# A decoder kernel: the cross-attention's context transposed, its first query weights split and its row statistics taken inside the last steps of the state-space layer

## The edit

The stage `transpose_context` is gone. Its work, the statistics of the layernorm and the split of the four first query weight tiles go into the last half group of `mamba_layer`: the context blocks are loaded into the convolution's buffers from step 3 on, blocks 0 and 1 are turned and split in step 6, 2 and 3 in step 7, 4 to 7 behind it. A row's statistics follow its addition to `X`. In `cross_attention` GpSimd instead of VectorE makes the lo part of the first key and value weights and turns `fill`; `keep` is turned ahead of the first softmax. To carry results over the join, `Held` allocates the context, one weight pair, the raw weights and the statistics once for all stages, which use them in place of tiles of their own.

```diff
...
-        mamba_layer(nc, t, X, ident)
-        with ExitStack() as kept:
-            ctx_hi = kept.enter_context(nc.sbuf_tensor("ctx_hi", [P, KT, T], F32R))
-            ctx_lo = kept.enter_context(nc.sbuf_tensor("ctx_lo", [P, KT, T], F32R))
-            cross_attention(nc, t, X, ident, ctx_hi, ctx_lo, layer=0)
-            quantised_linear(nc, t, X, ident, layer=0)
-            self_attention(nc, t, X, ident)
-            cross_attention(nc, t, X, ident, ctx_hi, ctx_lo, layer=1)
-        quantised_linear(nc, t, X, ident, layer=1, out=out)
+        held = Held(nc, whole, B, KT, T, D)
+        mamba_layer(nc, t, X, ident, held)
+        cross_attention(nc, t, X, ident, held, layer=0)
+        quantised_linear(nc, t, X, ident, held, layer=0)
+        self_attention(nc, t, X, ident, held)
+        cross_attention(nc, t, X, ident, held, layer=1)
+        quantised_linear(nc, t, X, ident, held, layer=1, out=out)
+class Held:
+    def __init__(self, nc, whole, B, KT, T, D):
+        def sb(name, shape, dt=F32):
+            return whole.enter_context(nc.sbuf_tensor(name, shape, dt))
+        self.ctx_hi, self.ctx_lo = (sb("held_" + n, [P, KT, T], F32R) for n in ("ctx_hi", "ctx_lo"))
+        self.wide_hi, self.wide_lo = (sb("held_" + n, [P, KT, D], F32R) for n in ("wide_hi", "wide_lo"))
+        self.raw_a = sb("held_raw_a", [P, KT, D])
+        self.raw_kv = sb("held_raw_kv", [P, 2, D])
+        self.mv = sb("held_mv", [P, B, 2])
+        self.rstd = sb("held_rstd", [P, B])
...
-def transpose_context(nc, ctx, ident, hi, lo, norm, load):
-    B, S, D = ctx.shape
-    KT = D // P
-    held, sb, ps, sem = scope(nc)
-    with held:
-        rows = sb("ct_rows", [P, B, D])
-        bank = [ps(f"ct_bank{i}", [P, KT, P]) for i in range(B)]
-        loaded, turned, hi_done, lo_done = (sem(f"ct_{n}") for n in ("loaded", "turned", "hi", "lo"))
-        with nc.Block() as block:
-            @block.sync
-            def _(sp):
-                sp.dma_start(rows[:], ctx.rearrange("b t d -> t b d")).then_inc(loaded, 16)
-                load(sp)
-            @block.gpsimd
-            def _(pool):
-                norm.factors(pool)
-            @block.tensor
-            def _(pe):
-                pe.wait_ge(loaded, 16)
-                for b in range(B):
-                    for kt in range(KT):
-                        last = nc.tensor.transpose(bank[b][:, kt, :], rows[:, b, kt * P:(kt + 1) * P], ident[:])
-                    last.then_inc(turned, 1)
-            @block.scalar
-            def _(act):
-                for b in range(B):
-                    act.wait_ge(turned, b + 1)
-                    nc.scalar.activation(hi[:, :, b * P:(b + 1) * P], bank[b][:], ACT.Copy).then_inc(hi_done, 1)
-            @block.vector
-            def _(dve):
-                norm.statistics(dve)
-                for b in range(B):
-                    dve.wait_ge(hi_done, b + 1)
-                    nc.vector.tensor_tensor(lo[:, :, b * P:(b + 1) * P], bank[b][:],
-                                            hi[:, :, b * P:(b + 1) * P].bitcast(F32), ALU.subtract).then_inc(lo_done, 1)
...
+        self.known = known
+        self.stats = sb(tag + "stats", [P, B * 6]) if stats is None and not known else stats
+        self.mv, self.power, self.rstd = held.mv, held.power, held.rstd
...
-        if layer == 0:
-            transpose_context(nc, t["ctx_4096"], ident, ctx_hi, ctx_lo, norm, lambda sp: load_qkv(sp, 0))
...
+        made = KT if layer == 0 else 0
...
+        first_pieces = [(m - made, m, 0) for m in range(made, NQKV)]
...
+                if layer == 0:
+                    for count, m, buffer in first_pieces:
+                        hi, lo, _ = piece(m, buffer)
+                        pool.wait_ge(s_whi, count + 1)
+                        nc.gpsimd.tensor_tensor(lo, source(m, buffer), hi.bitcast(F32), ALU.subtract).then_inc(s_wlo, 1)
+                    pool.wait_ge(s_const, 16 * NCONST)
+                    nc.gpsimd.tensor_scalar(fill[:], fill[:], 0.0, NEG_WHERE, ALU.is_equal, ALU.mult).then_inc(s_prep, 1)
...
+                        if isinstance(n, int) and n == 0:
+                            nc.vector.tensor_scalar(keep[:], keep[:], 0.0, SCALE, ALU.not_equal, ALU.mult).then_inc(s_prep, 1)
+                            dve.wait_ge(s_prep, 2)
...
-                split_weights(first_pieces)
+                    split_weights(first_pieces)
                 norm.rows(dve)
                 dve.wait_ge(s_const, 16 * NCONST)
-                if layer == 0:
-                    nc.vector.tensor_scalar(keep[:], keep[:], 0.0, SCALE, ALU.not_equal, ALU.mult).then_inc(s_prep, 1)
-                    nc.vector.tensor_scalar(fill[:], fill[:], 0.0, NEG_WHERE, ALU.is_equal, ALU.mult).then_inc(s_prep, 1)
-                    dve.wait_ge(s_prep, 2)
...
-        h_hi, h_lo = (sb("mb_" + n, [P, KT, T], F32R) for n in ("h_hi", "h_lo"))
+        h_hi, h_lo = held.ctx_hi, held.ctx_lo
...
+        ct_rows = [conv[:, 4 * i:4 * i + 4, :].rearrange("p b t -> p (b t)") for i in range(2)]
+        ct_rows += [padded[:].rearrange("p b t -> p (b t)")[:, i * D:(i + 1) * D] for i in range(2)]
+        stats = sb("mb_stats", [P, B, 6])
...
+        ct_banks = [ps_x[0][:], ps_x[1][:]] * 3 + [ps_s[:, 4 * i:4 * i + 4, :].rearrange("p h t -> p (h t)") for i in range(2)]
...
+                def load_context(c):
+                    if c >= 4:
+                        sp.wait_ge(s_ctT, c - 3)
+                    sp.dma_start(ct_rows[c % 4], t["ctx_4096"][c]).then_inc(s_ct[c % 4], 16)
+                def load_next(b):
+                    if b == 3:
+                        sp.wait_ge(s_act, 2 * G * NT)
+                    if b < 5:
+                        for c in (2 * b - 6, 2 * b - 5):
+                            load_context(c)
+                    if b < 7:
+                        return
+                    sp.wait_ge(s_wT, G * NW)
+                    for dst, name, n in ((held.raw_a[:], "wq", D), (held.raw_kv[:, 0].rearrange("p (c d) -> p c d", d=P), "wk", P),
+                                         (held.raw_kv[:, 1].rearrange("p (c d) -> p c d", d=P), "wv", P)):
+                        sp.dma_start(dst, t["L0_xattn_" + name].rearrange("(c p) f -> p c f", p=P)[:, :, 0:n]).then_inc(s_rawq, 16)
...
+                            if last and hf and b >= 3:
+                                load_next(b)
...
+                def row_factor(b):
+                    pool.wait_ge(s_mv, b + 1)
+                    nc.gpsimd.tensor_scalar(held.rstd[:, b:b + 1], held.mv[:, b, 1:2], 1.0, LN_EPS, ALU.mult, ALU.add).then_inc(s_rpow, 1)
+                    pool.wait_ge(s_rpow, b + 1)
+                    nc.gpsimd.tensor_tensor(held.rstd[:, b:b + 1], held.rstd[:, b:b + 1], power[:], ALU.pow).then_inc(s_rstd, 1)
...
+                def turn_context(b):
+                    pe.wait_ge(s_ct[b % 4], 16 * (b // 4 + 1))
+                    if b == 0:
+                        pe.wait_ge(s_gate, 2 * G * B)
+                    elif b >= 6:
+                        pe.wait_ge(s_neg, 2 * G * B)
+                    elif b >= 2:
+                        pe.wait_ge(s_ctlo, b - 1)
+                    for c in range(KT):
+                        last = nc.tensor.transpose(ct_banks[b][:, c * P:(c + 1) * P], ct_rows[b % 4][:, c * P:(c + 1) * P], ident[:])
+                    last.then_inc(s_ctT, 1)
...
+                        if last_of_all and b >= 6:
+                            turn_context(2 * b - 12)
+                            turn_context(2 * b - 11)
...
+                squares_of_tokens(G - 1, B - 1)
                 output(2 * G * B - 1, B - 1)
-                squares_of_tokens(G - 1, B - 1)
+                for b in range(4, B):
+                    turn_context(b)
...
+                            for c in (2 * b - 12, 2 * b - 11):
+                                take_context(c)
+                            for c in (2 * b - 12, 2 * b - 11):
+                                take_query_weights(c)
+                def take_context(b):
+                    act.wait_ge(s_ctT, b + 1)
+                    nc.scalar.activation(held.ctx_hi[:, :, b * P:(b + 1) * P], ct_banks[b].rearrange("p (c t) -> p c t", t=P),
+                                         ACT.Copy).then_inc(s_cthi, 1)
+                def take_query_weights(c):
+                    act.wait_ge(s_rawq, 48)
+                    act.wait_ge(s_gx, 2 * G * B)
+                    nc.scalar.activation(held.wide_hi[:, c], held.raw_a[:, c], ACT.Copy).then_inc(s_qhi, 1)
...
+                def row_statistics(b):
+                    dve.wait_ge(s_added, (G - 1) * B + b + 1)
+                    nc.vector.bn_stats(stats[:, b, :], X[:, b, :]).then_inc(s_stats, 1)
+                    dve.wait_ge(s_stats, b + 1)
+                    nc.vector.bn_aggr(held.mv[:, b, :], stats[:, b, :]).then_inc(s_mv, 1)
+                def split_context(b):
+                    dve.wait_ge(s_cthi, b + 1)
```

(143 more changed lines are left out.)

1 line of the change is left out of this document (added).

## The program it belongs to

```python
# state-space layer: ... gated output, RMS of each group, out projection, added to the residual
h = layernorm(x)
q = h @ wq;  k = ctx_4096 @ wk;  v = ctx_4096 @ wv     # 512 -> 4096, 1024, 1024
q, k = rope(q), rope(k)
s = where(mask == 0, NEG, q @ k.T * SCALE)
x = x + softmax(s) @ v @ wo
```

## Where the time went without the edit

| | |
|---|---|
| time, median of 3 (us) | 3519.34 (3515.56 to 3519.84) |
| profiled execution (us) | 3513.51 |
| its span (us) | 3511.7 |
| busy share of the span: TensorE, VectorE, ScalarE, GpSimd | 92%, 69%, 56%, 22% |
| share of the DMA engines | 11.0% |

### Profiler output for the unedited kernel

The page is one execution under the profiler, slowest core; times in us unless marked ns, Lnnn a source line. Parts: engine busy times, 40 slices in busy tenths (PEclk is TensorE's granted clock), DMA queues, the critical chain, the costliest instruction groups (busy, mean ns, idle before and its releaser), DMA issues. The chain is left out here.

```text
span 3511.7 us, 60075 instructions
## 1 busy us (share of the span) xinstructions
PE 3248.0 (92%) x20044; PEld 2735.2 (78%) x20044; DVE 2436.7 (69%) x4298; ACT 1965.3 (56%) x4210; POOL 758.9 (22%) x805
## 2 busy tenths in 40 slices
PE   5799999999999999999699999996799799999995
PEld 4688878888877888888578888885577588888884
DVE  5577777777777777777667767777666466666665
ACT  5476767767676776767544444442466344444441
POOL 3112121211112121111223333322110122222221
PEclk8899999999999999999899999997899799999998
DMA  2211111011111101111110110000100100001101
GB/s 69 63 40 39 40 40 34 25 43 40 40 40 40 34 25 43 40 39 40 55 46 31 47 33 31 31 13 7 49 0 0 51 31 31 31 32 32 42 1 45
DMA packets 112297, 123.96 MB, mean 35 GB/s; under 512 B 10261, under 2 KB 68010, under 8 KB 111994
## 3 DMA queue, kind: packets, MB, share of 16 engines
q1 hardware_dynamic: 111994, 120.04, 11.0%
HBM read 113.72 MB, written 6.29 MB: 34 GB/s over the span
## 5 line engine op out<-in xcount | busy, mean ns | idle before, releaser
L2021 DVE SCALAR_TENSOR_TENSOR mb_conv<-mb_padded,mb_conv_w,mb_conv 128x512 f32<-128x512 f32 x480 | 372.8, 779 | 102.9 <-ACT mb_conv L1858 61.1
L1588 POOL TENSOR_TENSOR mb_squares<-mb_squares 128x256 f32<-128x256 f32 x128 | 136.5, 1066 | 1209.9 <-ACT mb_squares L1909 1209.9
L210 PE MATMUL mb_ps_x<-mb_h_hi,mb_wg_hi 128*128 128x256 f32 x1024 | 300.1, 293 | 12.5 <-ACT mb_gate L1888 12.5
L212 PE MATMUL mb_ps_x<-mb_h_hi,mb_wg_lo 128*128 128x256 f32 x1024 | 287.7, 281 | 0.0
L211 PE MATMUL mb_ps_x<-mb_h_lo,mb_wg_hi 128*128 128x256 f32 x1024 | 287.6, 281 | 0.0
L210 PE MATMUL mb_ps_x<-mb_h_hi,mb_wx_hi 128*128 128x512 f32 x640 | 267.5, 418 | 2.6 <-ACT mb_conv L1858 1.1
L802 ACT ACTIVATE xa_probs<-xa_masked,xa_negmax 128x128 f32<-128x128 f32 x512 | 199.5, 391 | 115.8 <-DVE xa_negmax L923 115.8
L795 ACT ACTIVATE xa_o_hi<-xa_ps_o 128x512 fp32r<-128x512 f32 x128 | 76.5, 598 | 329.5 <-PE xa_ps_o L212 329.5
L212 PE MATMUL mb_ps_x<-mb_h_hi,mb_wx_lo 128*128 128x512 f32 x640 | 254.6, 398 | 0.0
L211 PE MATMUL mb_ps_x<-mb_h_lo,mb_wx_hi 128*128 128x512 f32 x640 | 253.1, 395 | 0.0
L210 PE MATMUL xa_ps_qkv<-xa_wq_hi,xa_q_hi 128*128 128x512 f32 x512 | 204.4, 399 | 14.2 <-DVE xa_v_lo L885 7.9
(11 more groups left out here) (382 smaller groups left out, 9389.6 us busy)
## 6 DMA issues: line engine op xcount, KB each, us to landing
mb_raw_x<-L_attn_in_proj_w SPq DMA_DIRECT2D x80, 256.0 KB, 2.7
mb_raw_g<-L_attn_in_proj_w SPq DMA_DIRECT2D x64, 256.0 KB, 2.7
mb_raw_o<-L_attn_out_proj_w SPq DMA_DIRECT2D x64, 256.0 KB, 3.1
xa_raw_a<-L_xattn_wq SPq DMA_DIRECT2D x8, 1024.0 KB
xa_raw_a<-L_xattn_wo SPq DMA_DIRECT2D x8, 1024.0 KB, 5.1
xa_raw_a<-L_xattn_Wq SPq DMA_DIRECT2D x8, 1024.0 KB
xa_raw_a<-L_xattn_Wo SPq DMA_DIRECT2D x8, 1024.0 KB, 5.3
mb_segment<-mb_sum_rows SPq DMA_DIRECT2D x256, 8.0 KB
```

The costliest lines, as they stand in the source:

```text
L210: nc.tensor.matmul(dst, a_hi, b_hi, start=first, stop=False)
L212: return nc.tensor.matmul(dst, a_lo, b_hi, start=False, stop=last)
L1588: nc.gpsimd.tensor_tensor(squares[:, 0:2, :], squares[:, 0:2, :], squares[:, 2:4, :], ALU.add).then_inc(s_pair, 1)
L2021: nc.vector.scalar_tensor_tensor(out=conv[:, part, :], in0=padded[:, part, j:j + P], scalar=taps[j], in1=conv[:, part, :], op0=ALU.mult, o ...
```

## Timing with the edit

New time over old: 0.9972, so close to no change.

The changed kernel takes 3507.97 us (median of 6, 3506.79 to 3511.43) against 3519.20 us for the kernel before (median of 6). The medians are 11.2 us apart. The means of the same executions, 3508.63 and 3518.47 us, are 9.8 us apart, and their ratio is 0.9972, with a 95% interval of 0.9962 to 0.9982. Over all 26 executions of the kernel before the median is 3517.66 us, 9.7 us above that of the change. The profiled execution of the changed kernel took 3508.05 us with a span of 3506.3 us.

A forecast was written before the change was run, and what follows sets the result against it. No throughput bounds the join, but one chain in which engines hand work on. 20.5 us of stage plus 0.7 of mask work less 9.4 of longer tail gives 11.8 us less: 3507.5 us expected, between 3499 and 3515.

The forecast's parts named there:

- the whole context stage falls away: At the join: the next stage begins with the normed rows at once, so 20.5 us go.
- it is more than the load's wait: At the join: the 20.5 us hold statistics, the wait for the context, its turning, a barrier and the weight splits.
- the work comes back in the tail nearly at full price: End of the state-space layer: moved VectorE work makes it end 2.1 + 9.8 - 2.5 = 9.4 us later.
- the term ahead of it: Before the last gating, in step 6: one row's statistics and two context blocks add 2.1 us.
- the hole ahead of the last output but one: VectorE's 4.98 us wait in the tail: takes no new work, which stands behind that output in program order.
- a mask operation leaves VectorE: Ahead of the first rotation: of two mask operations, fill's, 0.7 us, leaves VectorE for good.
- The sum: Whole join: 20.5 + 0.7 - 9.4 = 11.8 us less.
- it would end slower: Tail: nothing overlaps (14.6 us), small segment loads queue (up to 11.9): 26.5 against 21.2 us, about 3525 us; slower 0.04.

## Looking back

### Why the prediction came out near, and which of its steps missed

**The measured cause.** The change makes the kernel 0.28% faster (9.8 us by the means of the executions, 11.2 by the medians), because waits of VectorE are gone, and not because it has less work. From the last convolution of the state-space layer to the first normed row of the cross-attention VectorE is busy for 63.0 us before and 63.6 us after, and idle for 32.7 us before and 23.8 after. That is 8.9 us less waiting, 6.4 of it waits of the context stage that went with the stage, and 2.5 of it waits in the layer's last steps that moved work now fills. The row starts 8.3 us earlier. The same tiles shared with nothing moved gave 1.0001 of the time before, so the places of the tiles are not the cause.

**That the whole context stage falls away: right.** The prediction put 20.5 us on it, from the stage's first statistics to the first normed row. In the trace after, that row follows the layer's last operation by the 1.26 us of one barrier.

**That it is more than the load's wait: right.** The stage waited for 2 MB of context, and hiding only that looks like the cheap part of the change. With the rows loaded ahead and the stage otherwise kept, the kernel took 0.9988 of the time before, some 4 us less, of the 9.8 by the same measure; that kernel also loads its first weights later and waits 2.75 us for them. By the lines of the timelines, the rest lies in the second barrier and VectorE's waits for ScalarE around it, in the 2.5 us of waiting for the last output, which work now fills, and in the first key and value weights, which GpSimd splits now; these were not tried one by one.

**That the work comes back in the tail nearly at full price: right in kind, mis-sized.** The tail is the end of the state-space layer, from that convolution to the layer's last operation. Its growth was put at 9.4 us (2.1 before the last gating, 7.3 behind it); it is 12.2 us, from 73.9 us to 86.1. Behind the last gating it measured 7.7 us. The step that failed is the term ahead of it: 4.5 us instead of 2.1. The prediction counted there only what step 6 adds, one row's statistics and two context blocks. But the statistics of three more rows come in steps 3 to 5, each behind the addition of its row, and it left them out. Between the two traces the gatings of steps 4 to 7 shift by 0.6, 0.1, 1.6 and 2.1 us each against the one before: the 2.1 us of step 6 are as forecast, the other steps' some 2.2 us were put at nothing. In step 4 VectorE had been waiting, and that hid the row of that step; in step 5 it had not. Of step 5's 1.6 us the row's statistics are only 0.85. Another 0.54 us are the split of the gated output, which took 1.22 us in place of 0.68, since in the later order it started behind an operation of GpSimd instead of ahead of it; the lines are at the end. With the statistics put back to the head of the cross-attention the last gating came 3.0 us earlier, the layer's end 7.1 us earlier, and the stage was 7.5 us longer, with the same 0.9972 of the time before. Single traces differ, but not by enough to change this: against the kernel with only the shared tiles and the one with only the load moved, the growth ahead of the last gating is 4.2 and 5.0 us, and behind it 6.6 and 6.7.

**That the hole ahead of the last output but one takes none of the new work: right.** It measured 4.98 us before and 5.44 after. With four of the operations placed ahead of that output instead of behind it, 2.73 us of it were left and the first normed row came 2.3 us earlier.

**That a mask operation leaves VectorE: near in sum (0.8 us against 0.7), by luck.** From the first normed row to the first rotated queries it takes 12.5 instead of 13.35 us. But VectorE lost two operations of 0.7 us there, one of them only put off, and its busy time still rose from 9.9 to 10.7 us, since GpSimd now works beside it; the lines are below. And the kernel with the four operations placed ahead of the output, whose work in this stretch is the same, took 13.6 us, more than before. So no gain of this stretch is shown.

**The sum: closer than its terms.** The join gained 9.2 us up to the first rotated queries where 11.8 were forecast, short by about the missed 2.8 us of the tail. The medians show 11.2 us, but they flatter the forecast. By the means it is 9.8 us, and against the median of all 26 executions of before 9.7. That the median came out within 0.5 us of the forecast is luck in part. Nor is the join's 9.2 us sharp: it rests on one trace each, and the same join took 2.5 us longer with only the shared tiles.

**That it would end slower, if nothing overlapped and small loads queued behind the large ones: did not happen.** The megabytes of context and weights were issued in the last steps, and in these steps no wait of VectorE or TensorE ended on the small segment loads. The stretch that the prediction read as 11.9 us for this case is 11.8 in its rows (1734.82 to 1746.66), which changes nothing.

### What to carry to other kernels

Price a stage that is dissolved into another's tail by the idle time of the engine that does its work, not by its length: here 20.5 us of stage became 8.3 us of gain up to the first normed row, since the engine's busy time stayed at 63 us and only its idle time fell, by 8.9 us. Go through every step of the host loop that the new work touches, and ask in each whether the engine waits there or sets the pace. And place moved work in program order ahead of the wait that it is to fill, not behind it.

### What the runs showed of the hardware

GpSimd beside VectorE lengthened some of VectorE's operations. In the stretch where GpSimd now splits the first key and value weights, two of VectorE's row writes took 1.5 us in place of 0.55 (the kernel after, GpSimd's line and VectorE's):

```profile
1755.62 2.85 POOL L838 TENSOR_TENSOR xa_wkv_lo<-held_raw_kv,xa_wkv_hi 128x512 fp32r<-128x512 f32 x2 [4.00 <-ACT xa_wkv_hi L749]
```

```profile
1755.40 0.54 DVE L138 TENSOR_SCALAR xa_probs<-X,held_mv,held_rstd 128x512 f32<-128x512 f32 x1
1755.86 1.49 DVE L138 TENSOR_SCALAR xa_scaled<-X,held_mv,held_rstd 128x512 f32<-128x512 f32 x1
1757.27 1.49 DVE L138 TENSOR_SCALAR xa_qk<-X,held_mv,held_rstd 128x512 f32<-128x512 f32 x1
```

GpSimd's line holds two operations of 1.44 us, from 1755.62 and 1757.03. Each of the two long writes starts 0.24 us after the start of one of them and ends 0.29 us after its end; the write that started ahead of the first took 0.54. The prediction had counted work that goes to GpSimd as gone for VectorE; two such writes give back 1.9 us of it. The Trainium skill's "SBUF — State Buffer", section "SBUF: two separate sides", says that VectorE and GpSimd share a pair of ports as "an exclusive lock, not a bandwidth split", so that, where VectorE's operation is in a two-port mode, or has two inputs in SBUF against a GpSimd operation that reads SBUF, the later of the two waits for the whole of the earlier one. By that rule these two writes wait for GpSimd's operations and then run, and their ends agree. Another trace does not: with the statistics put back, three writes of 0.54 us each ran from 1752.84 to 1754.29, while GpSimd's mask operation is shown from 1751.60 to 1755.26 (spans on GpSimd are rough in this profile). So waiting for the whole of GpSimd's operation is not what every pair shows here.

Which of the two starts first also goes with the length of the split of the gated output in the layer's last steps. In all 16 steps of the last half group in the two traces the split took 0.68 or 0.69 us where it started no later than GpSimd's operation on the squares, and 1.22 or 1.23 where it started behind it. In step 5 of before it started with GpSimd's operation on the squares:

```profile
1710.57 0.68 DVE L2089 TENSOR_TENSOR mb_yT_lo<-mb_yg,mb_yT_hi 128x512 fp32r<-128x512 f32 x1
1710.58 1.27 POOL L1588 TENSOR_TENSOR mb_squares<-mb_squares 128x256 f32<-128x256 f32 x1 [5.14 <-ACT mb_squares L1909]
```

In step 5 of after it started behind it:

```profile
1718.88 1.13 POOL L1612 TENSOR_TENSOR mb_squares<-mb_squares 128x256 f32<-128x256 f32 x1 [3.30 <-ACT mb_squares L1963]
1719.34 1.22 DVE L2160 TENSOR_TENSOR mb_yT_lo<-mb_yg,mb_yT_hi 128x512 fp32r<-128x512 f32 x1
```
